# A reordered program for attention, a Walsh-Hadamard feed-forward and two layer norms on eight cores

## The edit

The host also stages x transposed: `xr` holds the columns of all rows outside the core's window (64 tiles of 128 x 1792, one load each), so that VectorE sums along the free axis; the window's own part is summed from the key tiles that attention loads anyway. `xt_own` holds the core's tokens transposed, reordered so that the tokens with attention of their own stand in the last of the eight tiles. Three buffers (`raw`) take all loads of GpSimd's queue in one order: 64 tiles of x, 8 of w_up, 8 of `xt_own`, the rest of w_up, w_up again, w_down, w_down again.

The attention rows are transposed and go through the Hadamard blocks by themselves; tiles 0 to 6 get the transformed mean row by two one-row products, tile 7 the whole band. The variance is taken from the transformed row. Tiles 0 to 3 are quantized before the up projection, tiles 4 to 7 during its first quarter. The up projection takes 64 steps of two feature blocks; the signs of w_up are made during its first 16 steps and used at once, and also parked for the other three quarters. Quantized rows stay in SBUF. The down projection goes by quarters of the output columns, 32 units of one bank each, with its signed weights made just ahead; x and the mean row are added at the end. The output rows are put back in order on the host.

```diff
+def _span(c):
+    t0 = c * T
+    q0 = -(-t0 // 10) * 10
+    nq = -(-(t0 + T) // 10) - q0 // 10
+    return t0, q0, nq
+
+
+def _order(c):
+    t0, q0, nq = _span(c)
+    strided = np.arange(nq) * 10 + q0 - t0
+    plain = np.setdiff1d(np.arange(T), strided)
+    return np.concatenate([plain[:OWN0], strided, plain[OWN0:]])
...
+        t0, q0, nq = _span(c)
...
+        xr = np.zeros((NREST, D), np.float32)
+        xr[:len(rest[:NREST])] = rest[:NREST]
...
+        m["x_own"] = own
+        m["xt_own"] = np.ascontiguousarray(
+            own.reshape(NT, 128, NCH, 128).transpose(0, 3, 2, 1)
+            .reshape(NT, 128, D))
+        m["xr"] = np.ascontiguousarray(
+            xr.reshape(4, XRW, NCH, 128).transpose(2, 0, 3, 1)
+            .reshape(NXR, 128, XRW))
...
+        def raw_free(s):
+            if s < 64:
+                return v_x, ("x", s)
+            if s < 72:
+                return a_w, ("abs", 0, s - 64)
+            if s < 80:
+                return v_z, ("xl", s - 72)
+            if s < 101:
+                return a_w, ("abs", 0, s - 72)
+            if s < 133:
+                return a_w, ("sgn", 0, s - 101)
+            if s < 162:
+                return a_w, ("abs", 1, s - 133)
+            return a_w, ("sgn", 1, s - 162)
...
             def keys(w):
                 if w >= 2:
                     sp.wait_ge(p_at.sem, p_at["s", w - 2])
+                    sp.wait_ge(v_x.sem, v_x["wr", w - 2])
                 else:
...
+            sp.wait_ge(v_at.sem, v_at["band"])
+            d_bp.dma(sp.dma_start(out=band_park, in_=band[0:NQ, :]), "all")
+
+            for m in range(16):
+                sp.wait_ge(a_w.sem, a_w["sgn", 0, 2 * m + 1])
+                d_pk[m % 3].dma(sp.dma_start(out=wup_park[m],
+                                             in_=uprb[m % 3][:, :]), m)
+            for m in range(16, NPAIR):
+                sp.wait_ge(p_f.sem, p_f["up", m - 3])
+                if m < 19:
+                    sp.wait_ge(d_pk[(m - 3) % 3].sem, d_pk[(m - 3) % 3][m - 3])
+                sp.wait_ge(d_pk[m % 16 % 3].sem, d_pk[m % 16 % 3][m % 16])
+                d_up[m % 3].dma(sp.dma_start(out=uprb[m % 3][:, :],
+                                             in_=wup_park[m % 16]), m)
...
-            for j in range(NXC):
-                if j >= NXS:
-                    gp.wait_ge(v_x.sem, v_x["x", j - NXS])
-                d_x[j % NXS].dma(gp.dma_start(
-                    out=xsl[j % NXS][:, :],
-                    in_=x_full[j // 2 * 128:j // 2 * 128 + 128,
-                               j % 2 * 1024:j % 2 * 1024 + 1024]), j)
...
-                        pm, pj = (s - 3) // 64, (s - 3) % 32
-                        d_wp[pj % 2].dma(gp.dma_start(
-                            out=(wdn_park if pm else wup_park)[pj],
-                            in_=w8b[pj % 2][:, :]),
-                            ("dn" if pm else "up", pj))
-                d_ws[s % 3].dma(gp.dma_start(
-                    out=wst[s % 3][:, :],
-                    in_=(wup_d if part < 2 else wdn_d)[i]), s)
+            for s in range(194):
+                if s >= 3:
+                    sg, key = raw_free(s - 3)
+                    gp.wait_ge(sg.sem, sg[key])
+                if 3 <= s < 13:
+                    gp.wait_ge(p_at.sem, p_at["w", min(31, 3 * (s - 3) + 2)])
+                dst = raw[s % 3][:, :]
+                if s < 64:
+                    dst, src = raw[s % 3][:, 0:XRW], xr_d[s]
+                elif s < 72:
+                    src = wup_d[(s - 64 + 3) % 32]
+                elif s < 80:
+                    src = xto_d[s - 72]
+                elif s < 101:
+                    src = wup_d[(s - 72 + 3) % 32]
+                elif s < 133:
+                    src = wup_d[s - 101]
+                elif s < 162:
+                    src = wdn_d[(s - 133 + 3) % 32]
+                else:
+                    src = wdn_d[s - 162]
+                d_r[s % 3].dma(gp.dma_start(out=dst, in_=src), s)
...
+            def bandflip():
+                te.wait_ge(v_at.sem, v_at["band"])
                 for k in range(4):
+                    b = bank("b", 0, k)
                     for j in range(4):
                         cc = 4 * k + j
                         mm = te.transpose(
...
+            def meanrow():
+                te.wait_ge(d_hh.sem, d_hh["all"])
+                te.wait_ge(a_z.sem, a_z["bf"])
+                te.wait_ge(v_z.sem, v_z["bf"])
                 for g in range(4):
+                    b = bank("m", 0, g)
                     for j in range(4):
                         for ts in range(2):
+                            c0 = (4 * g + j) * 128 + NQ
                             mm = te.matmul(
+                                pb[b][0:128 - NQ, :],
+                                (bh if ts == 0 else bl)[:, c0:c0 + 128 - NQ],
                                 hh4[:, j * 512:(j + 1) * 512],
                                 start=(j + ts == 0), stop=(j + ts == 4))
+                    p.up(mm, ("m", g))
+                    seen_by[b] = (v_z, ("ml", g))
+
+            def had(t, g):
+                b = bank("f", t, g)
+                if g == 0:
+                    te.wait_ge(v_z.sem, v_z["xl", t])
+                for j in range(4):
+                    c0 = (4 * g + j) * 128
+                    for src in (xh[t], xl[t]) + ((bh, bl) if t == 7 else ()):
+                        mm = te.matmul(
+                            pb[b][:, :], src[:, c0:c0 + 128],
+                            hh4[:, j * 512:(j + 1) * 512],
+                            start=(j == 0 and src is xh[t]),
+                            stop=(t == 7 and j == 3 and src is bl))
+                if t < 7:
+                    te.wait_ge(v_z.sem, v_z["ml", g])
+                    for row in (fmh, fml):
+                        mm = te.matmul(
+                            pb[b][:, :], onesb[0:1, :],
+                            row[0:1, g * 512:(g + 1) * 512],
+                            start=False, stop=(row is fml))
+                p.up(mm, ("f", t, g))
+                seen_by[b] = ((a_z, ("f", t, g)) if g % 2 == 0
+                              else (v_z, ("bf", t, g)))
 
...
+            def wsum(m, b):
+                claim(b)
+                te.wait_ge(v_w.sem, v_w["sum", m])
+                p_w.up(te.matmul(pb[b][:, 0:1], ones[:, :], wtot[:, m:m + 1],
+                                 start=True, stop=True), m)
+                seen_by[b] = (v_w, ("tot", m))
...
+            def up_proj(m):
+                q, b = m // 16, m % 3
                 claim(b)
...
+                if m % 16 == 0:
+                    te.wait_ge(a_z.sem, a_z["xq", 2 * q + 1, 1])
+                if m < 16:
+                    te.wait_ge(a_w.sem, a_w["sgn", 0, 2 * m + 1])
+                else:
+                    te.wait_ge(d_up[m % 3].sem, d_up[m % 3][m])
+                for c in range(2):
+                    for cc in range(NCH):
+                        c0 = c * D + cc * 128
+                        mm = te.matmul(
+                            pb[b][:, c * 256:(c + 1) * 256],
+                            upr[m % 3][:, c0:c0 + 128],
+                            xq[q][:, cc * 256:(cc + 1) * 256],
+                            start=(cc == 0), stop=(cc == NCH - 1))
+                p_f.up(mm, ("up", m))
+                seen_by[b] = (a_f, ("r", m))
...
+            for m in range(NSTEP):
+                if m < NPAIR:
+                    up_proj(m)
+                if m < 16:
+                    p, t, r = p_z, 4 + m // 4, m % 4
+                    if r < 2:
+                        had(t, 2 * r)
+                        had(t, 2 * r + 1)
+                    elif r == 3:
+                        flipq(t)
+                if blocks_at(m):
+                    had2(*blocks_at(m))
+                for t, k in flips_at(m):
+                    flip2(t, k, 6 + k % 2)
+                if m == 50:
+                    wsum(1, 7)
...
+            for n, (q, t) in enumerate(downs):
...
+                b = n % 3
+                claim(b)
+                if q == 0:
+                    te.wait_ge(a_f.sem, a_f["hqk", t, 3])
...
+                    if fc % 4 == 0 and t == 0:
+                        i = 8 * q + fc // 4
+                        te.wait_ge(a_w.sem, a_w["sgn", 1, i])
+                    c0 = fc * 512
+                    mm = te.matmul(
+                        pb[b][:, :], hq[t][:, fc * 128:(fc + 1) * 128],
+                        dn[q % 2][:, c0:c0 + 512],
+                        start=(fc == 0), stop=(fc == NFCH - 1))
+                p_y.up(mm, ("dn", q, t))
+                seen_by[b] = (v_y, ("e", q, t))
...
-            def add_rows(lo, hi):
-                v = v_x
+
+            def add_tiles(lo, hi):
                 for j in range(lo, hi):
-                    half = acc[:, j % 2 * 1024:j % 2 * 1024 + 1024]
-                    ve.wait_ge(d_x[j % NXS].sem, d_x[j % NXS][j])
```

(217 more changed lines are left out.)

1068 lines of the change are left out of this document (429 added, 639 removed).

## The computation

```python
scores = jnp.einsum('bhqd,bhkd->bhqk', q, k) / math.sqrt(HEAD_DIM)
scores = scores * mask            # i % 10 == 0 and i <= j < i + 10
probs = jax.nn.softmax(scores, axis=-1)      # the zeros take part
...
def hbitlinear(x, w, bits):
    xq = act_quant(fwht(x), bits)            # per-token absmax, 8 bits
    wq = weight_quant(w)                     # ternary, scale = mean(|w|)
    return jnp.einsum('bsd,fd->bsf', xq, wq)
h = hbitlinear(hidden_states, w_up, 8)       # 2048 -> 4096
h = jnp.square(jax.nn.relu(h))
return hbitlinear(h, w_down, 8)              # 4096 -> 2048
...
x = _layernorm(x + attn(x))
x = _layernorm(x + ffn(x))
```

## Where the time went without the edit

| what | value |
|---|---|
| median of three executions | 1751.46 us (1747.22 to 1756.29) |
| profiled execution, span of its slowest core | 1738.3 us |
| TensorE / VectorE / ScalarE busy | 1221.0 / 723.1 / 572.4 us |
| moved by the transfer engines | 399.52 MB, mean 230 GB/s |
| read from HBM / written | 356.78 / 41.94 MB |
| rounding one weight tile, L990 on VectorE | 1.28 us, 64 times |
| sign of one weight tile, L1325 on ScalarE | 2.00 us, 64 times |
| sum of absolute values of one weight tile, L1312 | 1.91 us, 64 times |
| chain that ended last | PE 40%, DMA 28%, DVE 15%, issue 11% |

### One profiled run, no edit

How to read it: one execution, slowest core, us unless ns; L and a number is a source line. 1 busy time by engine, 2 the same in 40 slices (tenths; PEclk the granted TensorE clock), 3 DMA queues, 4 the chain that set the end, 5 groups by cost and what they waited for, 6 DMA issues and landing times.

```text
span 1738.3 us, 20214 instructions; the slowest of 8 cores (1711.3 to 1738.3 us)
## 1 busy us (share of the span) xinstructions
PE 1221.0 (70%) x6665; PEld 823.3 (47%) x6665; DVE 723.1 (42%) x1222; ACT 572.4 (33%) x804; POOL 172.2 (10%) x325
## 2 busy tenths in 40 slices
PE   2737778988877467344332279996785877899996
PEld 0216778888767123122111157664553555444442
DVE  2234325535100001555564423676667567831212
ACT  0003310212332431344344367754453543120101
POOL 1111111211000000000011111101110110000000
PEclk9978775555588778777666699998987988999998
DMA  9997987969799995455435499974865766633231
GB/s 271 334 302 248 314 270 221 301 184 313 232 337 344 327 347 194 148 208 201 145 145 192 172 299 334 316 249 157 267 224 192 252 214 201 227 127 116 97 121 48
DMA packets 85589, 399.52 MB, mean 230 GB/s; under 512 B 10279, under 2 KB 10535, under 8 KB 53519
## 3 DMA queue, kind: packets, MB, share of 16 engines
q0 software_dynamic: 42128, 218.65, 37.8%
q1 hardware_dynamic: 43359, 179.59, 31.1%
HBM read 356.78 MB, written 41.94 MB: 229 GB/s over the span
## 4 chain that ended last, share of the span: by engine, by line
PE 40%; DMA 28%; DVE 15%; issue 11%; ACT 4%; DVEq 1%; POOL 0%; ACTq 0%; SPq 0%; POOLq 0%
PE pb L824 13%; DMA mem<-x_full 7%; PE pb L751 5%; DMA mem<-wo 4%; PE pb L556 4%; DMA mem<-wup_park 4%; PE pb L591 4%; DMA mem<-wv 3%; DMA mem<-wup 3%; DMA mem<-wk_t 3%; DVE mem L990 3%; PE pb L766 3%; PE pb L633 2%; DMA mem<-xw 2%; PE pb L648 2%
## 5 line engine op out<-in xcount | busy, mean ns | idle before, releaser
L751 PE MATMUL pb<-mem 128*128 128x256 bf16 x2048 | 250.3, 281 | 28.5 <-issue 15.9
L851 DVE TENSOR_TENSOR mem<-mem 128x1024 f32<-128x1024 f32 x128 | 154.7, 1223 | 215.0 <-DMA mem<-x_full 214.2
L751 PEld LDWEIGHTS pb<-mem 128*128 128x128 fp8e4 x2048 | 205.5, 101 | 75.5 <-issue 40.0
L824 PE MATMUL pb<-mem 128*128 128x512 fp8e4 x1024 | 226.6, 385 | 9.3 <-ACT mem L1434 5.7
L1325 ACT ACTIVATE mem<-mem 128x2048 fp8e4<-128x2048 f32 x64 | 127.3, 2001 | 267.4 <-DVE mem L990 257.5
L766 PE MATMUL pb<-mem 128*128 128x512 bf16 x512 | 139.8, 422 | 79.3 <-DVE mem L1119 79.3
L701 PE MATMUL pb<-mem 128*128 128x512 bf16 x256 | 68.4, 434 | 167.8 <-DVE mem L1010 167.8
L824 PEld LDWEIGHTS pb<-mem 128*128 128x128 bf16 x1024 | 101.2, 99 | 134.0 <-issue 16.9
L1312 ACT ACTIVATE mem<-mem 128x2048 f32<-128x2048 f32 x64 | 121.9, 1905 | 118.4 <-DMA mem<-wup 109.6
L1113 DVE TENSOR_TENSOR mem<-mem 128x256 f32<-128x256 f32 x128 | 54.1, 422 | 181.2 <-ACT mem L1413 180.6
L701 PEld LDWEIGHTS pb<-mem 128*128 128x128 bf16 x256 | 27.4, 109 | 210.8 <-issue 189.2
(11 more groups left out here) (140 smaller groups left out, 1299.8 us busy)
## 6 DMA issues: line engine op xcount, KB each, us to landing
mem<-x_full POOLq DMA_DIRECT2D x128, 512.0 KB, 11.9
mem<-wup POOLq DMA_DIRECT2D x64, 1024.0 KB, 11.0
mem<-wdn POOLq DMA_DIRECT2D x64, 1024.0 KB, 8.2
mem<-wup_park SPq DMA_DIRECT2D x128, 256.0 KB, 6.1
mem<-wq SPq DMA_DIRECT2D x16, 1024.0 KB, 11.6
mem<-wk_t SPq DMA_DIRECT2D x16, 1024.0 KB, 12.1
mem<-wv SPq DMA_DIRECT2D x16, 1024.0 KB, 14.1
mem<-wo SPq DMA_DIRECT2D x16, 1024.0 KB, 13.7
```

The source lines that it names most:

```text
L751: mm = te.matmul(pb[b][:, 0:256], ups[n % 4][:, cc * 128:(cc + 1) * 128], xq[:, cc * T + q * 256:cc * T + (q + 1) * 256], start=(cc == 0), ...
L824: mm = te.matmul(pb[b0 + ns][:, :], hql[t % 2][:, fc * 128:(fc + 1) * 128], dns[fc][:, ns * 512:(ns + 1) * 512], start=(fc == 0), stop=(fc ...
L851: v.up(ve.tensor_tensor(half, half, xsl[j % NXS][:, :], AX.add), ("x", j))
```

## Forecast, written ahead of the run

The prediction took the kernel to wait for bytes until the attention result, then for chains, with the down projection at TensorE's pace. Savings of 65 + 43 + 203 + 35 − 14 = 332 us of 1751 gave 1420 us, range 1345 to 1500.

## On the chip

The edit saved 18.9% of the run time.

The changed program takes 1422.19 us (median of five, 1416.62 to 1472.07), against 1751.46 us before: a ratio of 0.8115, 95% interval 0.8089 to 0.8141. In some executions the cores of one die run at a lower granted clock and take longer; ratios here compare the others alone. The profiled execution took 1427.57 us, its slowest core spans 1426.0 us.

The account below looks back on a forecast made before the run.

Parts of the forecast that it names:

- saving of 332 us: Whole kernel: 65 + 43 + 203 + 35 − 14 = 332 us saved, of 1751, giving 1420 us.
- 115 us: Transform: four of eight tiles stay ahead of the up projection, with shorter chains; 115 us, saving 203.
- nearly 100 us at 300 GB/s: Transform: the pass for absolute values of w_up still needs some 29 MB there, nearly 100 us.
- 10 MB for the bytes that leave: Value and output products: the stretch loses about 10 MB and falls from 218 to 175 us.
- 113 MB at 285 GB/s: Attention up to the column sum: about 113 MB moved at 285 GB/s takes 400 us instead of 465.
- 10.5 us for the loads, rounds and signs of each of its 16 steps: Up projection, first 16 pair steps: two weight loads and a store, about 2.6 MB, each; 10.5 us each, 168 us.
- The other three quarters: Up projection, other 48 steps: near TensorE's need, products plus a transform block, 5.9 us each, 283 us.
- start, refill and tail: Down projection: start, one weight refill and tail raise the products' 236 us to 265, instead of 251.
- 29.47 us for 128 products: Down projection: 32 units of 32 products at 29.47 us per 128 make 236 us.
- The rival: Shared buffers serialise loads: 51 column-sum tiles at 7 us (+130), 64 pair steps at 11 us (+250); 1800 us; chance slower 0.03.

## Review

### Why the prediction was right, and where its steps were off

The kernel went from 1751.46 to 1422.19 us, and the forecast, put together from five stages, was 1420. That it lies so near is luck in part, as the errors of its parts cancel. The time up to the value products was forecast 36 us too short and the up projection 13; the value and output products were forecast 10 us too long, the transform 8 and the down projection 11. That leaves 20 us by the spans (1406 forecast, 1426.0 measured). The forecast took its saving of 332 us from the median time, though, and there 329 us were saved, where the profiled spans differ by 312.

**Main cause: the transform stage, 320.0 to 106.5 us, 213.5 of 312.** The prediction gave it 115 us, because half of the tiles, the residual products, the transposes and the weight loads inside a tile's turn would go, and priced what stays by the bytes of the sums of |w_up|. The direction was right and the size near. What the runs show of its parts:
- The load, rounding and sign of w_up stood inside each token tile's turn. With 30 of 32 tiles of that pass left out of the kernel before, the stage took 211.8 us, 108 less, and the rest of the kernel was unchanged (1633.48 us beside 1740.41). The change does that pass under the first quarter of the up projection. There, leaving out 26 of its 32 tiles saved only 9.5 us (174.4 to 164.9): TensorE has 135.5 us of work in that quarter, and the four token tiles that moved in hold it nearly as long by themselves. The pass isn't free there: with those tiles taken out of the quarter TensorE had 95 us of work in 137.7 and waited 44.6 us for signs.
- The tile's own turn became shorter. With the signs left out, eight tiles took 211.8 us; with all eight tiles of the changed kernel ahead of the up projection they took 154.7 us, although 23 sums of absolute values had moved in beside them. Without the signs, moving the quantization behind the next tile's work took the stage from 211.8 to 201 us, most of it at the first tiles; a later tile still took 23.9 us, and the whole didn't move clear of noise (0.9336 of the kernel before, 0.9387 without the move). ScalarE's two row sums per tile account for 23 us: with them left out too, a tile took 19.3 us and the stage 178. So the turn was held by a circle through both engines, residual, row sums, copy and butterfly, and the order on one of them was not its limit. What remains, 178 to 155 us, goes with TensorE's work in the stage (138 to 112 us, no residual products and no row transposes); this was read from the windows and not tried alone.
- Four tiles under the up projection take 48 us off the stage (154.7 to 106.5) and put 37 into the up projection's first quarter (137.7 to 174.4). With all tiles ahead the kernel took 1434.04 us, by the ratios to the kernel before about 22 us more than the change, by the times 12.

The prediction priced the sums of absolute values by their bytes ("nearly 100 us at 300 GB/s"). The stage moved 207 GB/s over 106 us, 22 MB, with the transfers busy 0.60, so 300 GB/s is not its limit, and 115 us came near 106.5 partly by luck. The sums do hold the stage, but by their turns: in its chain six of their loads stand with 38.0 us, one behind another with ScalarE's sums and copies between, and the first product of the up projection, at 707.4 us, waits for the last sum (699.5 us) and for the scale, the rounding and the sign that follow. The tiles with these sums beside them came at 17.4 us; four without them, in another order, at 12.9. What the stage would take without the sums was not tried.

**Value and output products: forecast 175 us, 165.0 measured, from 215.3.** The prediction took 10 MB for the bytes that leave. In the kernel before, the 32 loads of w_up for the absolute sums shared this stage with the value and output weights. With 24 of them left out alone it took 155.5 us; the change moves 23 of the 32 out. So the loads that leave account for the whole gain, and their size was taken too small: by the windows the stage moved 68 MB before and 48 after.

**Up to the value products: forecast 400 us, 435.9 measured, from 467.2.** This is the largest mis-sized term: 65 us were forecast and 31.3 came, and its price, 113 MB at 285 GB/s, failed: the bytes by themselves don't set this time. Loading 8.4 MB less of x in the kernel before left the start at 466.7 us. Loads make up about half of the stage's chain in both kernels, so it does wait for loads, but not for the sum of their bytes. Two limits lay close together. One is TensorE's own sequence, from weights through the windows, whose last product started at 447.3 us. With the first x loads paced and VectorE's line shortened to 13 additions of x ahead of its part of the queries, and nothing else changed, it started at 422.2 us: TensorE's wait for VectorE there fell from 27.2 to 10.2 us, and the query and key weights landed sooner. These two were not tried apart. The other limit is the column sum, which in that run came last, so that the value products started at 478.0 us. Only both at once help: the changed kernel has the early order (last window product at 422.9 us), and its column sum is done on VectorE before that, at 417.1 us, without the 32 products of TensorE, about 7 us, that stood ahead of the value products before. By the rows these two make up 31.1 of the 31.3 us: 24.4 from the windows and 6.7 from the 32 products; from there to the value products it takes 13 us in both kernels.

**Up projection: forecast 451 us, 464.2 measured, from 484.8.** The first quarter was forecast at 168 us, 10.5 us for the loads, rounds and signs of each of its 16 steps, and took 174.4. The size came near by luck, as the reason was wrong: with most of the signs gone it still took 164.9 us, from TensorE's 135.5 us of work and 27.9 us of waits for the quantization of the four tiles that moved in. With those tiles ahead instead, each step did wait for its sign, but the quarter took 137.7 us, 8.6 a step. The other three quarters were forecast at 283 us and took 289.8, with TensorE busy 272.

**Down projection: forecast 265 us, 254.4 measured, from 251.0.** The forecast put 29 us on start, refill and tail, which was right (29.9 us are left beside them), and 236 us on the products, which kept TensorE busy for 224.5: the 29.47 us for 128 products that it multiplied by eight is one of the two long units before, and most take 27.6 to 27.9.

The rival, that three shared buffers would put every load behind the one before and make 1800 us, did not come: in the first quarter of the up projection the transfers moved 250 GB/s, and with the tiles ahead of it 315.

### What to carry to other kernels

Work that stands inside the turn of a chain over several engines costs its wait once per turn, and the same work under a stage that other work already holds costs little more (108 against 9.5 us here); so it pays to look at whose turn a pass stands in before making it faster. When swapping the order on one engine leaves a turn as long as it was, follow the circle through the other engines. Additions that stand early in VectorE's line kept TensorE waiting for 27 us here, far from the stage that needs their result. Where two limits end within some 20 us of each other, undoing one by itself shows little, so a measured zero, or the 9.5 us above, does not prove that a cost is free.

### What the runs showed of the hardware

The early loads of one queue slowed those of another here. With GpSimd's x loads going out as their buffers came free, a key weight tile of 1 MB, loaded by SyncE's queue, landed 12.1 us after its issue (median of 16); with the first x loads paced and VectorE's additions of them reordered it took 9.4 us, in the changed kernel 7.4 us. The Trainium skill, Trainium Kernel Development and Optimization, Key Constraints, says that transfers issued from the SyncE, ScalarE and GpSimd queues run on the same 16 DMA engines and interleave. These landing times agree with it.

TensorE's granted clock was at the lower of its two levels, 1.2 GHz, while the attention windows ran, before and after the change, though it was busy for most of that time. Windows of the kernel after, up to the end of the products of the attention windows (columns as in the windows by stage):

```profile
217.00:268.00 51.00, 39.80 (x175) 37.81 (x176) 31.21 (x31) 1.43 (x3) 5.28 (x10) 0.50 0.87 268
268.00:423.00 155.00, 132.01 (x595) 127.62 (x596) 83.07 (x59) 32.22 (x55) 18.48 (x35) 0.50 0.91 284
```

It was busy 132 of 155 us at a granted clock of 0.50, and 131 of 146 us at 0.50 in the kernel before. In the first quarter of the up projection 0.87 was granted at 138 busy of 175 us. No run here tells why, or what the full clock would have saved in this stretch.
